# Another order of VectorE, GpSimd and TensorE work in the sampling units and behind them

**Profile.** The page is one execution under the profiler, slowest core; times in us unless marked ns, Lnnn a source line. Parts: engine busy times, 40 slices in busy tenths (PEclk is TensorE's granted clock), DMA queues, the critical chain, the costliest instruction groups (busy, mean ns, idle before and its releaser), DMA issues.

```text
span 358.9 us, 6294 instructions
## 1 busy us (share of the span) xinstructions
PE 297.7 (83%) x2494; PEld 222.2 (62%) x2500; DVE 260.2 (73%) x522; ACT 186.1 (52%) x302; POOL 122.8 (34%) x104
## 2 busy tenths in 40 slices
PE   8788569646779896984797999879999999799992
PEld 7654469646779783431374867737767777577771
DVE  4682445888979835798875897776979989865551
ACT  1275365764530103594203974738765794765750
POOL 2069950008945101000010362411165624425342
PEclk9996788987999999999899999998999999999997
DMA  6509006900000019000000000000000000010001
GB/s 210 213 5 216 6 6 161 210 3 2 2 2 3 3 49 407 11 2 0 0 1 2 0 2 1 0 2 0 3 0 0 2 0 1 0 31 1 0 0 31
DMA packets 9253, 14.22 MB, mean 40 GB/s; under 512 B 923, under 2 KB 8379, under 8 KB 8840
## 3 DMA queue, kind: packets, MB, share of 16 engines
q1 hardware_dynamic: 9224, 13.82, 13.0%
HBM read 13.21 MB, written 0.61 MB: 39 GB/s over the span
## 4 chain that ended last, share of the span: by engine, by line
PE 37%; DVE 30%; issue 13%; ACT 11%; POOL 5%; DMA 2%; POOLq 0%; SPq 0%; ACTq 0%; DVEq 0%
PE ps L490 11%; DVE hidl L1213 4%; PE ps L597 3%; PE ps L608 3%; POOL hidl L1608 3%; PE ps L455 2%; POOL yT L1629 2%; DVE gmx L1018 2%; ACT steps L1330 2%; DMA maski<-in_mask_row 2%; ACT work L1271 2%; PE ps L621 2%; PE ps L366 2%; PE ps L449 1%; DVE xn L812 1%
## 5 line engine op out<-in xcount | busy, mean ns | idle before, releaser
L490 PE MATMUL ps<-tabs,steps 128*128 128x64 bf16 (+1 forms) x1200 | 50.0, 209 | 22.4 <-DVE steps L849 9.6
L490 PEld LDWEIGHTS ps<-tabs,steps 128*128 128x128 bf16 x1200 | 49.1, 105 | 25.1 <-issue 15.4
L1461 ACT ACTIVATE steps<-ps,p 128x512 f32<-128x512 f32 x64 | 44.0, 695 | 19.7 <-PE ps L703 14.0
L1271 ACT COPY work<-ps 77x512 f32<-77x512 f32 (+1 forms) x58 | 32.1, 582 | 38.9 <-PE ps L490 26.1
L1213 DVE TENSOR_TENSOR hidl<-steps,hidh 128x512 fp32r<-128x512 f32 x48 | 38.7, 827 | 17.4 <-ACT hidh L1271 17.0
L1608 POOL TENSOR_TENSOR hidl<-steps,hidh 128x512 fp32r<-128x512 f32 x16 | 20.6, 1288 | 62.3 <-DVE hidh L1207 62.3
L1512 POOL TENSOR_TENSOR rstd<-var,mhalf 128x4 f32<-128x4 f32 x8 | 8.1, 1014 | 77.9 <-DVE var L806 77.8
L366 PE MATMUL ps<-wsel,identb 128*128 128x512 bf16 x107 | 27.6, 394 | 6.6 <-DVE gmx L1018 6.0
L277 POOL TENSOR_TENSOR work<-work,wab 128x640 f32<-128x640 f32 x12 | 17.7, 1505 | 41.3 <-DVE wab L938 41.3
L1271 ACT COPY xT<-ps 128x512 f32<-128x512 f32 (+1 forms) x11 | 6.0, 544 | 43.4 <-PE ps L360 27.7
L724 PE MATMUL ps<-hidh,w2h 128*128 128x512 f32 x64 | 27.0, 422 | 1.8 <-DVE hidl L1213 0.8
(11 more groups left out here) (226 smaller groups left out, 637.0 us busy)
## 6 DMA issues: line engine op xcount, KB each, us to landing
work<-in_w SPq DMA_DIRECT2D x2, 2048.0 KB, 10.5
work<-places SPq DMA_DIRECT2D x8, 240.0 KB, 4.3
p<-in_pack SPq DMA_DIRECT2D x1, 1184.0 KB, 10.8
work<-places SPq DMA_DIRECT2D x4, 192.0 KB, 4.5
sel<-in_sel SPq DMA_DIRECT2D x1, 640.0 KB, 8.4
work<-places SPq DMA_DIRECT2D x4, 160.0 KB, 2.4
p<-in_pack SPq DMA_DIRECT2D x1, 602.0 KB, 5.1
work<-places SPq DMA_DIRECT2D x4, 144.0 KB, 4.2
```

The lines of the kernel that those rows point to most:

```text
L490: ins = mm(ps[:, 4 + q, (o * HO + h0) * 32:(o * HO + h1) * 32], steps[:, u % 2, t, o, q * P:q * P + P], tabs[:, b, part, at * 32:(at + h1 ...
L1271: s.copy(dst, src).then_inc(done, 1)
L1461: s.activation(hid[:, j, :], bank(3 + m % 4 if m % 4 < 3 else 0), ACT.Gelu, bias=f2("b1")[:, e * EJ + j:e * EJ + j + 1]).then_inc(h_sb, 1)
```

**Timings so far.**

| | us |
|---|---|
| median of 3 runs | 360.93 (359.4 to 361.27) |
| the profiled execution, its own time | 360.67 |
| its span in the profile | 358.9 |
| TensorE matmul / VectorE / ScalarE / GpSimd busy | 297.7 / 260.2 / 186.1 / 122.8 |
| first matmul (L490) of units 1 to 5, at | 44.75, 53.68, 59.87, 66.16, 71.38 |
| first matmul (L490) of units 6 to 9, at | 82.37, 89.71, 96.58, 103.13 |
| matmuls of one unit, as in unit 5 | 4.30 |
| last context sum (L455) ends at | 132.1 |

**Reference program.**

```python
xn = layernorm(x)                                  # 2 x 512 x 128
K, V, Q = ctx @ Wk.T + bk, ctx @ Wv.T + bv, xn @ Wq.T + bq
off = (Q @ Woff.T + boff)                          # 16 heads x 5 offsets per query
loc_x = mod(ref + off + loc, sign_lens)            # position of each sample
ix = ((loc_x / (W - 1) * 2 - 1 + 1) * W - 1) / 2
x0, dx = floor(ix), ix - floor(ix)
sk = 0.5 * ((1 - dx) * K[x0] + dx * K[x0 + 1])     # 0 outside the keys
sv = 0.5 * ((1 - dx) * V[x0] + dx * V[x0 + 1])
attn = softmax(sum_d(Q * sk) / sqrt(8), over the 5 samples)
x = x + (sum_k attn * sv) @ Wo.T + bo
# feed-forward: w_gate, w_up, w_down are rounded to 4 bits in blocks of 32
s = max(max|w_block| / 7, 1e-12); w = clip(round(w / s), -8, 7) * s
```

**Patch.** In VectorE's unit loop both step pairs of the next unit stand at the head of the unit, and the product and reduction of two quarters follow after the second of them (in unit 0, after the second step tile). The pairs of unit 2 are no longer shifted to later quarters (LATE_FETCH goes). The positions of batch 1 are transposed and copied earlier in unit 1. VectorE computes the weight scales in unit 0, and GpSimd rounds the weights ahead of its other work on the residual and `k1b`. TensorE does the context sums of tiles 0 and 1 after units 7 and 8. Behind the units VectorE weighs tiles 4 to 7, with the second softmax half between, and adds the two sides of tile 7, so that its context sum has five matmuls. TensorE also gets one filler matmul ahead of each of six `spread` matmuls of unit 0, and fewer fillers in the tail.

```diff
@@ -230,7 +230,6 @@
 
 
         ORDER = ((0, 0), (3, 0), (0, 1), (3, 1), (1, 0), (4, 0), (1, 1), (4, 1), (2, 0), (2, 1))
-        LATE_FETCH = (1,)
 
         CHB = (3, 4, 5, 6, 1, 2)
         GATE_PEAKS = ((0, 2), (2, 4), (4, 5), (5, 6))
@@ -451,9 +450,10 @@
             def context_sum_T(t):
 
                 b, q = t // QT, t % QT
-                for i in range(2 * NK):
+                some = range(0, 2 * NK, 2 if t == NT - 1 else 1)
+                for i in some:
                     ins = mm(ps[:, b, q * P:q * P + P], terms[:, t, i, :], ident,
-                             start=(q == 0 and i == 0), stop=(i == 2 * NK - 1), skip_group_check=True)
+                             start=(q == 0 and i == 0), stop=(i == some[-1]), skip_group_check=True)
                 return ins
 
             def project0(n):
@@ -465,6 +465,10 @@
                 ins.then_inc(o_ps, 1)
 
             for i in range(ZT):
+                if i == 4:
+                    pe.wait_ge(tab_f, 4)
+                if i >= 4:
+                    keep_warm(1, identb[:], sel[:, 0:4, :].rearrange("p n m -> p (n m)"), 7)
                 spread(0, i)
             pe.wait_ge(v1_sb, 2)
             cuts = [0, 3, 6, 8, 10]
@@ -473,13 +477,13 @@
                     if u + 1 < SPREAD:
                         for i in range(cuts[q], cuts[q + 1]):
                             spread(u + 1, i)
-                    if u == 1 and q == 2:
-                        positions_T(1, 0)
                     if k == 0 and q == 0:
                         pe.wait_ge(*((tab_act, 3) if b == 0 else (tab_pool, 1)))
                     if q == 0:
                         pe.wait_ge(step_act, unit_steps(u, False))
                         pe.wait_ge(step_dve, unit_steps(u, True))
+                    if u == 1 and q == 0:
+                        positions_T(1, 0)
                     if u >= 1:
                         pe.wait_ge(prod_done, 2 * (u - 1) + q // 2 + 1)
                     for i in range(ZT):
@@ -491,25 +495,29 @@
                                      tabs[:, b, part, at * 32:(at + h1 - h0) * 32], start=(i == 0 and part == 0),
                                      stop=(i == ZT - 1 and part == 2), skip_group_check=True)
                     ins.then_inc(smp_ps, 1)
-            pe.wait_ge(wsel_in_s, 16)
-            pe.wait_ge(t8_sb, 2)
-            for q in range(QT):
+                if u in (len(UNITS) - 3, len(UNITS) - 2):
+                    q = u - len(UNITS) + 3
+                    if q == 0:
+                        pe.wait_ge(t8_sb, 2)
+                    pe.wait_ge(val_done, q + 1)
+                    context_sum_T(q)
+            for q in (2, 3):
                 pe.wait_ge(val_done, q + 1)
                 ins = context_sum_T(q)
             ins.then_inc(cT_ps, 1)
-            keep_warm(3, identb[:], warm, 1)
+            pe.wait_ge(wsel_in_s, 16)
+            keep_warm(2, identb[:], warm, 1)
             project0(0)
-            pe.wait_ge(val_done, QT + 1)
+            pe.wait_ge(val_dve, 1)
             context_sum_T(4)
-            keep_warm(5, identb[:], warm)
-            pe.wait_ge(val_done, QT + 2)
+            pe.wait_ge(val_dve, 2)
             context_sum_T(5).then_inc(cT_ps, 1)
-            keep_warm(4, identb[:], warm)
+            keep_warm(3, identb[:], warm)
             project0(1)
             pe.wait_ge(wab_done, 3)
-            keep_warm(6, identb[:], warm)
-            for n, t in enumerate((7, 6)):
-                pe.wait_ge(val_dve, n + 1)
+            keep_warm(4, identb[:], warm)
+            for t in (6, 7):
+                pe.wait_ge(val_dve, t - QT + 1)
                 ins = context_sum_T(t)
             ins.then_inc(cT_ps, 1)
             project0(2)
@@ -941,27 +949,42 @@
                 for q in range(QT):
                     if u + 1 < SPREAD:
                         step_tile(u + 1, 2 * q + 1)
-                    elif u + 1 < len(UNITS) and q - (2 if u in LATE_FETCH else 0) in (0, 1):
-                        step_pair(u + 1, (3, 4)[q % 2])
-                    if q % 2 == 0:
-                        score_part(u, q)
-                    if u == 2 and q == QT - 1:
+                    elif u + 1 < len(UNITS) and q == 0:
+                        for t in range(TO):
+                            if t not in SYM:
+                                step_pair(u + 1, t)
+                    if u == 0 and q == 0:
                         weight_scales()
                     if u == NK and q == 0:
                         softmax_end(0, 0, QT, 1)
+                    if q % 2:
+                        score_part(u, q - 1)
                     if u == 2 * NK - 1 and q == 1:
                         softmax_start(1, 0, 2)
-                        softmax_end(1, 0, 2, 2)
                 if u == NK - 1:
                     softmax_start(0, 0, QT)
+            softmax_end(1, 0, 2, 2)
             softmax_start(1, 2, QT)
-            softmax_end(1, 2, QT, 3)
-
-            dve.wait_ge(wab_done, 3)
-            for q in (3, 2):
+
+            def weigh(q):
+
                 for side in range(2):
                     ins = weigh_values(v, 1, q, side)
-                ins.then_inc(val_dve, 1)
+                if q < QT - 1:
+                    ins.then_inc(val_dve, 1)
+                    return
+                link(ins)
+                both = terms[:, QT + q, :, :].rearrange("p (k s) d -> p k s d", s=2)
+                v.tensor_tensor(both[:, :, 0, :], both[:, :, 0, :], both[:, :, 1, :], ALU.add).then_inc(val_dve, 1)
+
+            dve.wait_ge(step_act, unit_steps(len(UNITS) - 1, False))
+            dve.wait_ge(wab_done, 2)
+            weigh(0)
+            weigh(1)
+            softmax_end(1, 2, QT, 3)
+            dve.wait_ge(wab_done, 3)
+            weigh(2)
+            weigh(3)
 
             def add_rows(c, src):
 
@@ -1350,16 +1373,16 @@
                         for i in range(cuts[q], cuts[q + 1]):
                             if not dve_makes(i):
                                 step_tile(u + 1, i)
-                    elif u + 1 < len(UNITS) and q - (1 if u in LATE_FETCH else 0) in SYM:
-                        step_pair(u + 1, q - (1 if u in LATE_FETCH else 0))
+                    elif u + 1 < len(UNITS) and q in SYM:
+                        step_pair(u + 1, q)
+                    if u == 1 and q == 1:
+                        positions_copy(1, 0)
                     if q % 2:
                         act.wait_ge(smp_ps, 4 * u + q + 1)
                         if u == NK and q == 1:
                             act.wait_ge(dx_done, 1)
                         values = ps[:, 3 + q:5 + q, :].rearrange("p q (n d) -> p q n d", d=2 * HD)[:, :, :, HD:2 * HD]
                         copy(smp[:, b, q - 1:q + 1, k, :].rearrange("p q (n d) -> p q n d", d=HD), values, smp_sb)
-                    if u == 1 and q == 3:
-                        positions_copy(1, 0)
                     if u == NK and q == 0:
                         exponent(1, 0, QT)
                     if u == len(UNITS) - 1 and q == 1:
@@ -1515,14 +1538,13 @@
                 for c in range(2):
                     root_half(n, c)
 
-            def weigh(b, q, n):
-
-                pool.wait_ge(wab_done, n)
-                freed = NK if b == 0 else len(UNITS) - 1
-                pool.wait_ge(step_act, unit_steps(freed, False))
-                pool.wait_ge(step_dve, unit_steps(freed, True))
+            def weigh(q):
+
+                pool.wait_ge(wab_done, 1)
+                pool.wait_ge(step_act, unit_steps(NK, False))
+                pool.wait_ge(step_dve, unit_steps(NK, True))
                 for side in range(2):
-                    g_done = weigh_values(g, b, q, side)
+                    g_done = weigh_values(g, 0, q, side)
                 g_done.then_inc(val_done, 1)
 
             link(g.memset(mhalf[:], -0.5))
@@ -1564,6 +1586,15 @@
                 else:
                     ins.then_inc(tab_pool, 1)
 
+            pool.wait_ge(wqs_done, 1)
+            n = wqs.shape[2]
+            wall = p2[:, AT2["wgate"][0]:AT2["wdown"][1]].rearrange("p (n i) -> p n i", i=BLOCK)
+            wq3 = wdq[:].rearrange("p (n i) -> p n i", i=BLOCK)
+            link(g.tensor_tensor(wq3, wall, wqs[:, 2, :].unsqueeze(2).broadcast_to([P, n, BLOCK]), ALU.mult))
+            link(g.tensor_scalar(wdq[:], wdq[:], 1.0, ROUND, ALU.mult, ALU.add))
+            link(g.tensor_scalar(wdq[:], wdq[:], -ROUND, 1.0, ALU.add, ALU.mult))
+            link(g.tensor_scalar(wdq[:], wdq[:], 7.0, -8.0, ALU.min, ALU.max))
+            g.tensor_tensor(wq3, wq3, wqs[:, 1, :].unsqueeze(2).broadcast_to([P, n, BLOCK]), ALU.mult).then_inc(wdq_done, 1)
             pool.wait_ge(xn_done, 2)
             pool.wait_ge(p2_in, 16)
             g.tensor_tensor(xr[:], xr[:], f2("bo").unsqueeze(1).broadcast_to([P, NT, D]), ALU.add).then_inc(xres, 1)
@@ -1575,19 +1606,8 @@
```

(30 more changed lines are left out.)

**Estimate beforehand.** It took VectorE, not TensorE, to set the pace, its step pairs standing behind products that wait for ScalarE's copy. Savings of 6.4 + 3.2 + 4.2 = 13.8 us gave 347 us; predicted 347.5 us, range 343 to 354.

**After the run.** Faster: a run takes 4.3% less time than it did.

| | before | after |
|---|---|---|
| median | 360.16 us (359.13 to 361.27, 4 runs) | 345.09 us (343.49 to 345.73, 4 runs) |
| ratio | | 0.9574, 95% interval 0.9525 to 0.9624: 15.1 us faster |
| span of the profiled execution | 358.9 us | 343.9 us |
| VectorE / ScalarE / GpSimd busy | 260.2 / 186.1 / 122.8 us | 263.5 / 186.3 / 118.7 us |

VectorE works 3.3 us more and GpSimd 4.1 us less, mainly since VectorE took two tiles over from GpSimd. What went is waiting. In the experiments the medians are over all runs and the ratios leave out executions in a slower state, in which the traces of two kernels, the order alone and the rounding put back, happened to be taken.

A forecast was written before the change was run, and what follows sets the result against it.

The forecast's parts named there:

- Units 1 to 4: Sampling units 1 to 4: tiles and pairs ahead of products start unit 5 near 65 instead of 71.38 us, saving 6.4 us.
- Units 5 to 9: Later sampling units: unit 6 starts 9 instead of 11.0 us after unit 5; 5.6 us saved, context sums take 2.4 back.
- that case: Units 5 to 9 before the two context sums' cost is taken off: 5.6 us saved in all.
- the two context sums: TensorE, units 8 and 9: 2.3 us each, costing about 2.4 us there, but leaving the 9.18 us at the tail's head.
- GpSimd's rounding of the weights: Moved to about 43 us on, it stretches early pairs; without it later, unit 9 runs at TensorE's pace.
- The tail: Behind unit 9: sums leave, tile 7 drops 1.2 us of matmuls, softmax is not stretched; 4.2 of 5.8 us taken.
- The way to slower: Rounding cancels units 1 to 4's gain, sums delay units 8 and 9 by 4.6 us, VectorE's weighings end tail: 364 us.

**Why the prediction was right.**

The kernel was forecast at 347.5 us (343 to 354) and took 345.09 us. The main cause is the one it named first: **VectorE made the steps of the next unit behind a product that had to wait for ScalarE's copy of this unit, so TensorE ran dry between most units; with the steps put ahead of the products (and the pairs of unit 2 no longer delayed), and nothing else changed, the kernel took 348.63 us instead of about 360** (ratio 0.9679, interval 0.9621 to 0.9737). With everything else changed and the old order it took 357.65 us. Two waits of that kind have a part in it: the step tiles of unit 1 during unit 0 (changed alone: 352.98 us) and the step pairs of all later units (changed alone: 351.37 us). Together they save less than the sum of the two, 11.5 us and not 16.4.

- **Units 1 to 4: 6.4 us forecast, 9.1 measured.** The mechanism was right, the term too small. Unit 1 was put near 40 us and started at 38.55. GpSimd's stretch of VectorE's pairs was taken at 4.4 us for every two; the trace has 3.42, 2.77, 4.06 and 2.99 us. The units came 5.3 to 6.6 us apart, not 7. The forecast also had no term for TensorE's clock: the granted clock was 0.57 from 44 to 48 and from 54 to 58 us before the change, where unit 2 took 5.87 us, and after it units 1 to 3 took 4.30 us each. Against that, units 4 and 5 took 10.01 us after it, where two take 8.44 at full clock (0.50 from 58 to 60 us). How much the clock made of the 9.1 us stays open.
- **Units 5 to 9: 3.2 us forecast, 2.1 measured.** Unit 6 was said to wait for the first product, 9 us behind unit 5; it did, and started 9.9 us behind it, after 5.61 us of idle time that a product ended (L305). Behind this idle time TensorE ran at half clock, and two units took 11.14 us instead of 8.44; the unit behind the same wait did so before the change too (5.58 instead of 4.30 us). Without the context sums between units, 5.3 of the 5.6 us forecast for that case came, so the miss lies mostly in the price of the sums.
- **The step that failed: the two context sums that TensorE does between units.** They were to fill gaps, at a cost of 2.4 us among the units for 4.6 us less in the tail. With them put back into the tail the kernel took 342.25 us, not more than the 345.09 us of the change. Unit 9 then ended 3.4 us sooner, and the tail was 0.6 us shorter instead of 4.6 us longer. TensorE had a gap of 1.47 us ahead of unit 8 and none ahead of unit 9 for sums of 2.3 us each; and the head of the tail has one, since the projection waits for a copy behind VectorE's second softmax half (3.68 us idle with the sums moved, 0.24 us without). In the timed runs the difference is smaller than its uncertainty; in the traces it is 3.8 us.
- **Not borne out: that GpSimd's rounding of the weights, moved to the front, gives units 7 to 9 time.** With the rounding alone put back to its old place the kernel took 344.47 us, the same within the noise. The stretched pairs only changed places, and unit 9 started 6.45 us behind unit 8 either way, since one of the moved sums stands between them. What the rounding would do without these sums was not run.
- **The tail: 4.2 us forecast, 3.4 measured, by another way.** It went from 24.8 to 21.5 us behind unit 9, and with the sums put back to 20.9 us. So the gain does not come from the sums that left it. The rows put it elsewhere: with the sums put back, TensorE idles 1.0 us less ahead of the first projection, and from that projection to the end of the last context sum it takes 11.0 instead of 13.8 us. There the last sum takes 3.51 instead of 4.63 us, which the forecast had, and most of the rest is fewer fillers (3.5 us of them before, 1.8 after), which it had not priced. These parts were not run apart.
- **The way to slower (364 us) did not come.** Its parts were real, stretched pairs and delayed units 8 and 9, but the new order made several times more.

By stages the sum was 13.8 us, and 14.6 us came up to the last context sum: one term 2.7 us too small, two others 1.9 us too large together. That the sum came so near is in part luck, since these errors run against each other.

A point of the trace bears on the pairs: before the change a pair alone takes 0.65 to 0.75 us, and the one that started at 93.92 us, just behind the start of a GpSimd multiplication that ran from 93.81 to 95.93 us, took 2.56 us, to 96.48: 0.55 us longer than that multiplication. The five other pairs of 1.5 us and more in that trace also ended 0.55 us behind the GpSimd instruction in which they began. So such a pair does not run slower, it stands still first. The Trainium skill, page "SBUF — State Buffer", section "Who interferes with whom", says the same: VectorE's two-port modes and GpSimd share a port pair, and the second to issue is blocked for the whole of the other's instruction. By that rule, the trace agrees.

**What to carry to other kernels.**

On an engine that works through its queue in order, put what feeds the next stage ahead of what must wait for this one: here that gave some 10 us (348.63 us against about 360) without removing an instruction. A gap of one engine seen before a change need not be there after it; work moved "into the gap" must be checked against the new schedule, and here it delayed two units. When two engines hinder each other, moving one's work only pays if the other's instructions beside it are of a kind that isn't stretched, or have slack: VectorE's products kept their 0.67 to 0.69 us beside GpSimd, its step pairs did not keep their 0.75.

**What the runs showed of the hardware beside that.**

TensorE's granted clock cost time for which the forecast had no term. Two windows of the changed kernel, in units 6 and 8, show its two levels. A row has the window, its length, the busy time and count of PE, PEld, DVE, ACT and POOL, then the granted clock, the DMA share and GB/s:

```profile
74.00:76.00 2.00, 2.00 (x36) 2.00 (x34) 2.00 (x3) 0.00 (x0) 2.00 (x3) 0.50 0.00 0
...
86.00:88.00 2.00, 2.00 (x63) 2.00 (x61) 1.81 (x3) 0.29 (x2) 0.00 (x0) 1.00 0.00 0
```

At 0.50, 1.2 GHz, 36 matmuls take the time of 63 at 2.4 GHz. The Trainium skill, page "TensorE: Matmul & The Clock Gate", section "Part 1: The HAM clock gate", lists the same two levels, 1.2 and 2.4 GHz; by that table, the trace agrees.

The same matmuls far behind the change show it too. First the changed kernel, then the one with the order alone:

```profile
222.12 3.79 PE L629 MATMUL ps<-work,v 77*32 77x512 f32 x32 [0.81 <-ACT work L1294]
```

```profile
221.82 6.52 PE L620 MATMUL ps<-work,v 77*32 77x512 f32 x32 [0.81 <-ACT work L1272]
```

Both kernels have the same code there, reached it 0.3 us apart and waited equally long (0.81 us), yet from 221 to 229 us the granted clock was 0.95 in one execution and 0.59 in the other, which came out of this stage 3.7 us later by the table load of the GELU (229.19 against 232.90 us). The same 32 matmuls took 6.44 us in the trace of the kernel with the rounding put back, and 3.79 us in the traces of the five other kernels. This says nothing of the code, and the 3.5 us between the medians of the change and of the order alone stay open.

The six fillers of unit 0 brought about nothing, as far as the traces show. In the changed kernel unit 0's first 30 matmuls took 1.20 instead of 2.13 us, but began 7.04 us after the first `spread` matmul instead of 5.87. In the execution with the rounding put back, which has the same fillers and a granted clock of 1.00 there, they began 5.42 us after it; in the one with the new order in unit 0 only, without fillers, 5.37 us. The fillers were not run alone.
